# Layer 0 of a twelve-stage network: one program per stage, and attention scores in four groups of 32 rows

**Trace summary.** How to read it: one execution, slowest core, us unless ns; L and a number is a source line. 1 busy time by engine, 2 the same in 40 slices (tenths; PEclk the granted TensorE clock), 3 DMA queues, 4 the chain that set the end, 5 groups by cost and what they waited for, 6 DMA issues and landing times. The chain is left out here.

```text
span 4313.5 us, 51717 instructions
## 1 busy us (share of the span) xinstructions
PE 3646.5 (85%) x17354; PEld 2158.5 (50%) x17354; DVE 2241.4 (52%) x5187; ACT 1391.6 (32%) x2971; POOL 1363.4 (32%) x1971
## 2 busy tenths in 40 slices
PE   5778679799999978688869899999696878996996
PEld 3456447444555557333334454545574344444563
DVE  3346445464564558455536665756323336665443
ACT  2224111243343346122224444444132124441221
POOL 1013014142242326232235444444312134443111
PEclk8888889899999989788879999999798889997998
DMA  3000000100000000000010000000321000004221
GB/s 108 0 19 27 0 13 1 42 1 1 1 1 1 1 12 1 21 1 1 1 44 1 1 1 1 1 1 1 140 83 59 0 26 1 1 1 170 81 67 59
DMA packets 48968, 106.99 MB, mean 25 GB/s; under 512 B 6548, under 2 KB 38676, under 8 KB 46420
## 3 DMA queue, kind: packets, MB, share of 16 engines
q1 hardware_dynamic: 42580, 87.06, 5.6%
q0 software_dynamic: 6144, 16.79, 1.2%
HBM read 75.25 MB, written 28.57 MB: 24 GB/s over the span
## 5 line engine op out<-in xcount | busy, mean ns | idle before, releaser
L2249 POOL TENSOR_SCALAR probs<-probs,inv_sum 128x512 f32<-128x512 f32 x640 | 436.3, 695 | 961.3 <-DVE inv_sum L2370 961.0
L2207 ACT ACTIVATE probs<-psum_banks,neg_max 128x576 f32<-128x576 f32 x640 | 468.6, 737 | 711.4 <-DVE neg_max L2449 711.4
L2449 DVE TENSOR_REDUCE neg_max<-psum_banks 128x1 f32<-128x576 f32 x640 | 454.7, 752 | 192.9 <-PE psum_banks L2082 186.4
L2082 PE MATMUL psum_banks<-keys_T,queries_T 64*128 64x288 f32 x2560 | 406.7, 437 | 40.8 <-ACT probs L2207 28.4
L2379 DVE COPY probs_T<-psum_banks 128x512 f32<-128x512 f32 x640 | 408.8, 680 | 20.0 <-PE psum_banks L2011 20.0
L2082 PEld LDWEIGHTS psum_banks<-keys_T,queries_T 64*128 64x128 f32 x2560 | 225.1, 189 | 267.8 <-ACT probs L2207 162.1
L2011 PE MATMUL psum_banks<-ident,probs 128*128 128x128 f32 x2560 | 351.8, 281 | 3.2 <-POOL probs L2249 2.3
L2011 PEld LDWEIGHTS psum_banks<-ident,probs 128*128 128x128 f32 x2560 | 276.3, 141 | 130.4 <-POOL probs L2249 73.8
L2041 PE MATMUL psum_banks<-probs_T,values 128*64 128x512 f32 x1280 | 307.3, 604 | 2.2 <-issue 2.2
L3950 PE MATMUL psum_banks<-w_L_experts_up,sorted_T 128*128 x552 | 255.8, 600 | 0.4 <-issue 0.3
L3886 POOL DMA_INDIRECT normed<-expert_outputs,row_index x64 | 65.5, 1023 | 413.7 <-DMA expert_outputs<-expert_rows 264.7
(11 more groups left out here) (509 smaller groups left out, 6416.5 us busy)
## 6 DMA issues: line engine op xcount, KB each, us to landing
expert_outputs<-expert_rows SPq DMA_DIRECT2D x92, 128.0 KB, 1.7
group_normed_T<-sorted_rows SPq DMA_DIRECT2D x20, 512.0 KB, 4.1
w_L_experts_down<-in_L_experts_down SPq DMA_DIRECT2D x2, 4096.0 KB, 33.8
row_vectors<-in_rows SPq DMA_DIRECT2D x1, 5120.0 KB, 34.2
sorted_rows<-zero_rows SPq DMA_DIRECT2D x4, 1024.0 KB, 9.3
w_L_xattn_Wkv<-in_L_xattn_Wkv SPq DMA_DIRECT2D x2, 2048.0 KB, 9.1
w_L_experts_up<-in_L_experts_up SPq DMA_DIRECT2D x1, 4096.0 KB, 12.1
x_res<-in_x SPq DMA_DIRECT2D x1, 2048.0 KB, 7.3
```

The costliest lines, as they stand in the source:

```text
L2082: last = pe.matmul(k.ps[:, 2 * h + a, 0:HALF], qT[r, b % 2, j, t * P:(t + 1) * P], kT[r, j, k0:k0 + HALF], start=True, stop=True)
L2207: act.activation(prob[:, g % PB, h * w:(h + 1) * w].rearrange("p (a n) -> p a n", a=2), k.ps[:, 2 * h:2 * h + 2, 0:HALF], ACT.Exp, bias=nm ...
L2249: pool.tensor_scalar(w, w, inv[:, g % 4, h:h + 1], 1.0, ALU.mult, ALU.mult).then_inc(shared, 1)
L2449: dve.tensor_reduce(nmax[:, g % 4, h:h + 1], k.ps[:, 2 * h:2 * h + 2, 0:HALF], AX.XY, ALU.max, negate=True).then_inc(maxed, 1)
```

**Old kernel.**

| what | us |
|---|---|
| time, median of three | 4322.22 |
| the profiled execution, its own time | 4315.53 |
| span of the profile | 4313.5 |
| TensorE (PE) busy | 3646.5 (85%) |
| VectorE (DVE) busy | 2241.4 (52%) |
| ScalarE (ACT) busy | 1391.6 (32%) |
| GpSimd (POOL) busy | 1363.4 (32%) |
| mean granted clock of TensorE | 0.905 |

**Reference program.**

```python
x = x + _L0_attn_ref(_layernorm(x), ...)
# layernorm; product to complex states; rotation and decay scanned over the tokens;
# out-projection times a sigmoid gate; residual; layernorm; 256 -> 1024 (silu) -> 256
x = x + _L0_xattn_ref(_layernorm(x), ctx_1024, ctx_1024, fside, wq, bq, wk, bk, wv, bv, wo, bo)
# 16 heads of 16 features, 64 keys a batch, a log weight on each key, softmax
x = x + _L0_ffn_ref(_layernorm(x), ln1_g, ln1_b, w1, b1, ln2_g, ln2_b, w2, b2)
# layernorm; 256 -> 1024 with ternary weights; gelu; layernorm over 1024; 1024 -> 256 with ternary weights
```

**Modification.**

- The first and the third stage become one program each, unrolled over the batches. TensorE, ScalarE, VectorE and GpSimd go through the steps of several batches in an interleaved order; transposed rows, states and gates have two buffers.
- The feed-forward stage makes its hidden rows transposed (features on the partitions), with the up bias in ScalarE's gelu. Its second layernorm is taken out of the product: the gain is multiplied into the down weights, a column of ones gives the sum, squares are made by ScalarE and added by VectorE, and two constant rows are made once.
- The weights of cross-attention and of the feed-forward part are loaded in the first stage, and the ternary weights are quantised at its end. x comes in one load a batch. The zero fill of the sorted rows moves from the start of the kernel to the feed-forward stage.
- Cross-attention scores: four products of 32 rows (two heads each) and 128 columns into four banks. An item waits for VectorE to have read the one before (it was the third before), and the products with the values have one bank (they had two).

```diff
 def l0_ffn(k):
+            @block.sync
+            def _(sp):
+                k.fill(sp)
...
+                def down(s):
+                    pe.wait_ge(moved, PER * (s + 1))
+                    for t in range(TT):
+                        n = TT * s + t
+                        bank = 4 + t
+                        if s:
+                            pe.wait_ge(centred, n - TT + 1)
+                        elif t < 2:
+                            pe.wait_ge(rows_moved, t + 1)
+                        for j in range(HC):
+                            pe.matmul(ps[:, bank, 0:D + 1], h[:, s % 2, j, t * P:(t + 1) * P], w2g[:, j, :],
+                                      start=j == 0, stop=j == HC - 1)
+                        pe.wait_ge(square_added, (HC - 1) * (s + 1))
+                        pe.matmul(ps[:, bank, D + 1:D + 2], acc[:, s % 2, t * P:(t + 1) * P], k.ones[:, 0:1], start=True,
+                                  stop=True).then_inc(downed, 1)
+
+                turn(0)
+                up(0)
+                turn(1)
+                up(1)
+                rows()
+                for s in range(B):
+                    down(s)
+                    if s + 2 < B:
+                        turn(s + 2)
+                        up(s + 2)
...
 def l0_attn(k):
...
+                units_of("turn", 0)
+                pe.wait_ge(in_loaded, 32)
+                beta_and_gate(0)
+                units_of("turn", 1)
+                beta_and_gate(1)
+                couple()
+                pe.wait_ge(out_moved, 2)
+                outputs(0)
+                units_of("turn", 2)
+                beta_and_gate(2)
+                units_of("middle", 0)
+                pe.wait_ge(mlp_loaded, 32)
+                units_of("up", 0)
+                outputs(1)
+                down(0)
+                units_of("middle", 1)
+                units_of("turn", 3)
+                beta_and_gate(3)
+                units_of("up", 1)
+                outputs(2)
+                down(1)
+                units_of("middle", 2)
+                units_of("up", 2)
+                outputs(3)
+                down(2)
+                units_of("middle", 3)
+                units_of("up", 3)
+                totals()
+                down(3)
...
+                load(angles_loaded, count)
+                load(in_loaded, w_in, gate)
+                k.load_x(sp, 1)
+                load(out_loaded, coup, w_out)
+                load(rows_loaded, k.w0["rows"])
+                k.load_x(sp, 2)
+                k.load_x(sp, 3)
+                load(mlp_loaded, w1, w2)
+                load(ternary_loaded, *ternary)
+                load(others_loaded, *k.side_inputs())
...
 def l0_xattn(k):
...
-                        pe.wait_ge(keys_set, 2 * b + c + 1)
+                        pe.wait_ge(keys_set, KC)
...
-                        if n >= 3:
-                            pe.wait_ge(weighted, n - 2)
-                        pe.matmul(ps[:, n % 3, :], qT[:, b % 2, c, t * P:(t + 1) * P],
-                                  km[:, b, H * c:H * c + H, :].rearrange("p h n -> p (h n)"), start=True,
-                                  stop=True).then_inc(scored, 1)
+                        if n:
+                            pe.wait_ge(weighted, n)
+                        for g in range(4):
+                            r = slice(32 * g, 32 * g + 32)
+                            last = pe.matmul(ps[:, g, 0:P], qT[r, b % 2, c, t * P:(t + 1) * P],
+                                             km[r, b, c, :, :].rearrange("p s n -> p (s n)"), start=True, stop=True)
+                        last.then_inc(scored, 1)
...
-                        if j >= 2:
-                            pe.wait_ge(stored, j - 1)
+                        if j:
+                            pe.wait_ge(stored, j)
...
-                            last = pe.matmul(ps[:, 5 + j % 2, W * a:W * a + W], pT[:, j % 2, a, :],
+                            last = pe.matmul(ps[:, 6, W * a:W * a + W], pT[:, j % 2, a, :],
...
-                        dve.tensor_tensor(prob[:, n % 4, :, :], ps[:, n % 3, :].rearrange("p (h n) -> p h n", h=H),
-                                          logw[:, 0, b * NK:(b + 1) * NK].unsqueeze(1).to_broadcast([P, H, NK]),
-                                          ALU.add).then_inc(weighted, 1)
+                        dve.tensor_tensor(prob[:, n % 4, :, :].rearrange("p (g s) n -> p g s n", s=2),
+                                          ps[:, 0:4, 0:P].rearrange("p g (s n) -> p g s n", s=2),
+                                          logw[:, 0, b * NK:(b + 1) * NK].unsqueeze(1).unsqueeze(1).to_broadcast(
+                                              [P, 4, 2, NK]), ALU.add).then_inc(weighted, 1)
```

More of the change, by code:

```diff
@@ L81, in __init__ @@
         self.sorted_y = [nc.dram_tensor(f"expert_outputs_{g}", (SORTED * P, D), F32).ap() for g in range(GROUPS)]
+        self.x_loaded = [ctx.enter_context(nc.semaphore(f"batch_loaded_{b}")) for b in range(B)]
         self.filled = ctx.enter_context(nc.semaphore("sorted_rows_filled"))
@@ L87, in vec, with load_x, fill, begin_layer0 @@
         return self.vecs[:, self.slots_v[n][0]:self.slots_v[n][1]]
+    def load_x(self, sp, b):
+        rows = slice(TT * b, TT * b + TT)
+        sp.dma_start(self.x[:, rows, :], self.dram["x"][:, rows, :]).then_inc(self.x_loaded[b], 16)
+    def fill(self, sp):
+        for g in range(GROUPS):
+            for n in range(0, SORTED, 8):
+                some = min(8, SORTED - n)
+                sp.dma_start(self.sorted_x[g][n * P:(n + some) * P, :].rearrange("(n p) d -> p n d", p=P),
+                             self.zeros[:, :].unsqueeze(1).to_broadcast([P, some, D])).then_inc(self.filled, 16)
+    def begin_layer0(self, ctx):
+        names = ["L0_xattn_" + n for n in ("wq", "wk", "wv", "wo")] + ["ctx_T_twice", "head_mask2", "L0_side", "L0_ffn_w1",
+                                                                       "L0_ffn_w2"]
+        self.w0 = {n: self.weight(n, ctx) for n in names}
+        mine = [r for r in ROWS if r.startswith("L0_")]
+        self.first_row = self.slots_r[mine[0]][0]
+        src = self.dram["rows"][:, self.first_row:self.slots_r[mine[-1]][1]]
+        self.rows = self.sb("row_vectors", list(src.shape), ctx)
+        self.w0["rows"] = Loaded(self.rows, src)
+    def side_inputs(self):
+        return [w for n, w in self.w0.items() if n != "rows" and not n.startswith("L0_ffn_")]
     def begin_stage(self, n, ctx):
         pre, tiles = STAGE_ROWS[n]
+        if pre == "L0_":
+            return
         if tiles:
@@ L342, in _ @@
[L342 to L390, removed]
-                    for t in range(TT):
[L392 to L429, removed]
-                        for t in range(TT):
-                            last = pe.transpose(k.ps[:, c % 4, t * P:(t + 1) * P], h[:, t, c * P:(c + 1) * P],
-                                                k.ident[:, :])
-                        last.then_inc(s_turned, 1)
-                    pe.wait_ge(s_ready, HC // 2)
-                    pe.wait_ge(dve_ready, HC // 2)
-                    for t in range(TT):
-                        if t >= 2:
-                            pe.wait_ge(freed, t - 1)
-                        for c in range(HC):
-                            last = pe.matmul(k.ps[:, 4 + t % 2, 0:D], hT[:, c, t * P:(t + 1) * P], w2[:, c, :],
-                                             start=c == 0, stop=c == HC - 1)
-                        last.then_inc(down, 1)
@@ new lines, in batch_stats, with batch_scale @@
+                def batch_stats(s):
+                    for t in range(TT * s, TT * s + TT):
+                        dve.bn_stats(stat[:, t, :], k.x[:, t, :]).then_inc(stats, 1)
+                    dve.wait_ge(stats, TT * (s + 1))
+                    for t in range(TT * s, TT * s + TT):
+                        dve.bn_aggr(mv[:, t, :], stat[:, t, :]).then_inc(aggr, 1)
+                def batch_scale(s):
+                    dve.wait_ge(aggr, TT * (s + 1))
+                    dve.wait_ge(rstd, s + 1)
+                    if s >= 2:
+                        dve.wait_ge(unit_made, PER * (s - 2) + KC)
+                    for t in range(TT * s, TT * s + TT):
+                        dve.tensor_scalar(xr[:, s % 2, t % TT, :], k.x[:, t, :], mv[:, t, 0:1], rs[:, 1, t:t + 1],
+                                          ALU.subtract, ALU.mult).then_inc(normed, 1)
@@ new lines, in add @@
+                def add(n):
+                    dve.wait_ge(centred, n + 1)
+                    dve.wait_ge(inverted, n + 1)
+                    dve.wait_ge(biased, n // TT + 1)
+                    dve.scalar_tensor_tensor(out=k.x[:, n, :], in0=y[:, n % 2, :], scalar=var[:, 3, n:n + 1],
+                                             in1=k.x[:, n, :], op0=ALU.mult, op1=ALU.add).then_inc(added, 1)
+                batch_stats(0)
+                batch_stats(1)
+                batch_scale(0)
+                batch_scale(1)
```

(119 more changed lines are left out.)

711 lines of the change are left out of this document (437 added, 274 removed).

**Outcome.** Faster: a run takes 3.9% less time than it did.

The changed kernel took 4153.93 us (median of four runs, 4142.06 to 4164.94) against 4322.23 us (4320.02 to 4325.47): 168.3 us less, a ratio of 0.961 with a 95% interval of 0.958 to 0.964. The profiled execution took 4151.07 us, its span is 4149.3 us, 164.2 us under the span before; the mean granted clock is 0.909 (it was 0.905).

What follows compares the result with a forecast made beforehand. Layer 0 was taken as bound by chains inside a pass, neither by one engine throughout nor by transfers. First stage minus 90, feed-forward minus 87 and cross-attention minus 18 make minus 195 us: 4127 us, range 4100 to 4165.

Steps and rivals of the forecast that it cites:

- First stage, forecast -90 us: Layer 0's first stage: joined batches fill each other's waits, 168 us of TensorE plus two 12 us waits, 192 instead of 282 us.
- the forecast for the first transpose: Start of the first stage: about 12 us ahead of TensorE's work, since the zero fill no longer occupies 9.91 to 20.93 us.
- Feed-forward, forecast -87 us: Layer 0's feed-forward: joined batches, no hidden transposes, normalising and quantising mostly under products; 140 us instead of 227 us.
- Cross-attention, forecast -18 us: Layer 0's cross-attention: four row groups may halve 33.0 us of scores, VectorE waited for more often, weights already there; minus 18 us.
- The early weights, the other part of the forecast: Cross-attention: weights already there at the stage's start, counted within the minus 18 us without a size of its own.
- Nothing later gives it back: Stages behind layer 0: they run one after another, so the whole minus 195 us stays in the kernel's time.
- The way to slower that was named: Joined programs' in-order queues block each other, 32 score items wait 2 us each, squares and sums add: 4390 us; slower 0.02.

**Why the prediction was right, and where it was not.**

The forecast was 4127 us with a range of 4100 to 4165; 4153.93 us lies inside it, and 168.3 us came where 195 were forecast. The main causes of the measured outcome lie in layer 0, which ends at 458.4 us instead of 632.7 us, 174.4 us earlier. In the first stage (88.9 us) it is that one batch's products fill another's waits: with the batches put one after another 61.6 us were gone. In feed-forward (79.6 us) it is that the chain of waits itself is gone, and the same edit cost only 3.4 us there. Cross-attention gave 5.9 us.

**First stage, forecast -90 us, measured -88.9 us: right in size and in kind.** The step was that one batch's products fill another's waits, so that the stage costs TensorE's work at the full clock (168 us by the estimate, 164.6 us in the trace, at a granted clock of 1.00) plus a start. With the new program left as it was and only its order put back to one batch after another, the stage grew by 61.6 us: 38.5 us of idle time on TensorE, and 23.1 us because the same products ran at a mean clock of 0.89. So about two thirds of this gain are overlap, and more than a third of the overlap's gain is clock. With the zero fill alone put back at the start the stage was 17.9 us longer (one execution); the forecast for the first transpose was 12 us and it began at 12.65 us. The two do not have to add up exactly; about 9 us are left, which no run took apart, for the loop's barriers, table loads and copies. The Trainium skill says in "TensorE: Matmul & The Clock Gate", section "HAM oscillation — how this bites in real kernels", that a loop whose compute is short against its waits (there for transfers) goes back to the slow clock in every round. This trace has the same falls with longer compute: in the first old pass TensorE worked 45.3 of 58.3 us, and the granted clock was 0.51 from 68 to 78 us, around the end of a wait of 6.85 us for VectorE, and 1.00 in the next 10 us; each of the four passes has a mean of 0.86 or 0.88.

**Feed-forward, forecast -87 us, measured -79.6 us: the size was near, the reason given for the largest part was wrong, and that the size still came near is partly luck.** The step that failed is that the old passes' waits (TensorE was idle for 50.6 of 194.0 us in them) would go because the next batch's products fill them. With the new kernel's batches put one after another on TensorE the stage grew by only 3.4 us. The waits are gone because the chain is. Before, 14.2 us lay between a batch's up and down products (a wait of 7.07 us on VectorE's passes over the hidden rows, 6.10 us of transposes, 1.00 us for copies) and 4.08 us between passes. After, a batch alone has 0.78 us there, since the hidden rows are made transposed and the layernorm is taken after the product. A batch went from 48.3 to 30.7 us. Whether overlap alone would have filled the waits of the old chain no run shows. What the forecast had right are TensorE's work (the transposes of the hidden rows go; 131 us with the two constant rows by its sum, 128.1 us in the trace) and the start: with the norm of all batches and the quantising it went from 32.1 us (410.06 to 442.18) to 7.7 us (315.35 to 323.03), because quantising now lies under the last products of the first stage. These 24.4 us are read from the traces, not from a run of their own. The 7.4 us that were missed: the forecast took the stage before as 227 us, from 408 to 635 us, where by its first and last instructions it was 222.7 us, and the stage after as 140 us where it is 143.0 us.

**Cross-attention, forecast -18 us, measured -5.9 us: this step failed.** It counted half of the scores' 33.0 us of busy time as time of the stage, nearly all of the 18 us. The busy time did halve, to 16.8 us. But it counts overlap with the next products: from start to start the old scores took 0.86 us an item (0.94 us where no other group stood ahead), the row groups 0.44 us, and 0.15 us of the difference go back around them, 0.1 us ahead of them, where the trace shows the row groups' first weights no longer loading under the product before, and 0.05 us in the transposes behind. So an item saved 0.27 us in most slots and 0.35 us (2.19 to 1.84) in the plain ones, 7.0 us from the sixth item on. At the stage's start the new form loses 3.9 us. There an item waits for VectorE to read the one before (1.73 us ahead of the second scores), and after it the clock was at its lower level for about 10 us (0.53 in that window), so that a query product of 1.96 us took 3.76 us. With the old scores and their banks put back the second fall was gone and the stage took 125.7 us instead of 122.4 us, 3.3 us being the net of the two and of 0.15 us at the stage's end. With 17 unread products in those first waits (one execution) the clock stayed at 1.00 and the stage took 119.0 us. The early weights, the other part of the forecast, brought 2.6 us (128.3 to 125.7 us): VectorE no longer waits 4.06 us for the table of log weights ahead of its first scaling, but the norm and the reciprocal root ahead of that scaling take 3.4 us of the old 6.1 us anyway. The Trainium skill, "TensorE: Matmul & The Clock Gate", section "The mechanism", describes that products on different row groups overlap. The trace agrees as to the overlap: eight instructions of 128 columns on 32 rows keep the queue for 0.43 us, two of 512 columns on 128 rows, 1024 columns in both cases, for 0.86 us. That overlap is real and does not settle what a stage gains by it.

**"Nothing later gives it back": not borne out in the traces, and not fully explained.** The nine stages behind layer 0, whose instructions are unchanged, took 3684.0 us instead of 3673.8 us, 10.2 of the 30.8 us by which the forecast of minus 195 us was off by the spans (minus 164.2). The kernel before, delayed by 4.9 us after layer 0 and otherwise unchanged, also needed 6.9 us more for them, so a difference of that size does not need a change to carry it. The profile before was also one of the shorter runs: 4315.53 us, where the median is 4322.23 us. By the medians less is missing: 174.4 us of layer 0 against 168.3 us of the whole leaves 6.1 us behind layer 0, and for the delayed kernel 6.9 us of the whole less 4.9 us of delay leave 2.0 us. What is seen is that the drops of the clock move: in the third layer's attention the same 1984 products took 401.9 us at a mean clock of 0.78, against 392.8 us at 0.80. Open remains why that stage took 486.7 to 494.9 us in all six profiles with the new layer 0, and 482.1 and 482.6 us in the two with the old one. The Trainium skill, in the page named above, section "What's actually happening", says that the number of products caught at the slow clock changes from run to run with the phase at which the kernel meets the activity monitor. The scatter here is in keeping with that: the changed kernel's four runs, of one program, lie between 4142.06 us at a mean granted clock of 0.913 and 4164.94 us at 0.906. It doesn't explain a difference that is always of one sign.

The way to slower that was named, queues that block one another so that nothing overlaps and a wait of 2 us for VectorE at each of the 32 score items, didn't come: even with the first stage's batches one after another the kernel took 4212.75 us, and TensorE waited for VectorE at two items only, 2.0 us in all. The size of the miss is thus 12.1 us in cross-attention, 7.4 us in feed-forward, 1.1 us in the first stage and 10.2 us behind layer 0, 30.8 us by the spans.

**What to carry to other kernels.**

Before crediting overlap, put the order back alone: in one stage it was worth 61.6 us of 88.9, in another 3.4 of 79.6, where a shorter chain had done the work. Count TensorE's idle stretches twice, once for the time and once for the clock of the products behind them. Take the price of an instruction from start to start and not from its busy time: the scores' busy time fell by 0.5 us an item, most slots by 0.27 us, because part of it had lain under other products and some of it went back around the new form. A shallower buffer shows first where the pipeline fills, so look at the first items, not at the steady ones. A large transfer ahead of the first loads can cost more than its issue: the first norm 10.5 us later here, and then a wait of 7.3 us for a small table behind it (one execution).

**What the runs showed of the hardware that was not expected.**

- Short waits at the filling of a pipeline, 1.73 and 0.30 us after a stage that had begun with TensorE idle, were followed by a stretch at a granted clock of 0.53; with unread products in them it was 1.00. The fall came in all four profiles with these waits.
- The first weights of four row groups began to load with the scores themselves (both at 245.13 us), where those of the full array began 0.42 us ahead (243.12 and 243.54 us). The products behind them then started 0.43 us after the first instead of 0.86 us, for the same 1024 columns.
- With a 4.9 us delay between two stages the nine unchanged stages behind it were 6.9 us longer in the profile, though the medians of whole runs differ by 6.9 us in all, delay included. Differences of 10 us in 4150 therefore need more than one profile on each side.
- The fill's six issues took 11.0 to 11.4 us of the queue wherever they stood (9.91, 315.31 and 4.03 us), and the first stage was 17.9 us longer with them ahead of it (one execution), while beside the feed-forward stage they left no wait in the trace.
